# End of an attention batch: where the output product, the gate and the stores of the last batch stand

## The chip, the cores and the metric

One core of a Trainium2 chip runs the whole program: five engines (TensorE = PE, VectorE = DVE, ScalarE = ACT, GpSimd = POOL, SyncE = SP), each with its own instruction queue, 16 DMA engines, SBUF with 128 partitions, and PSUM with 8 banks of 128 x 512 fp32. Engines wait for each other on semaphores that the kernel writes by hand. The metric is the device time of one execution in microseconds (us), median over the runs; less is better.

## The reference

`x` is (8, 512, 512) fp32, that is 4096 tokens with D = 512. The function is

```
xn  = layernorm(x)
s   = softmax(q k^T / sqrt(32)) v  @ out_w.T + out_b      # 16 heads of 32, q, k, v = xn @ Wqkv.T + b
g   = silu(moe(xn) + shared_mlp(xn))                      # 32 experts, top 4 of 3 groups, capacity-bound
out = x + s * g
```

The part that matters here is the last line and the output product in `s`: for each batch of 512 tokens, the contexts of the 16 heads (512 x 512) times `out_w.T` (512 x 512), plus `out_b`, times the gate `g`, plus `x`.

## The kernel before

The program runs three stages one after the other: tokens (norm, router, shared network), experts, attention. The change lies in the attention stage, in its last group of heads.

**Precision.** Every fp32 product is made of three passes in the fp32r type: each operand is split in a high and a low part, and high x high, low x high and high x low are summed in PSUM. `ctx_hi`, `ctx_lo` hold the contexts, `w_hi`, `w_lo` the weights (columns 3D to 4D are `out_w.T`).

**Groups and slots.** There are B = 8 batches and G = 4 groups of GH = 4 heads for each, so 32 groups g = 4b + j and 128 heads ("units"). The last batch is b = 7; its last group is g = 31 (j = 3), and its last two heads are units 126 and 127. Each group has 2 GH = 8 slots s; a slot handles half a head (a `pair` of 128-key tiles). `over_groups` unrolls the first six groups, runs a hardware loop over the middle, and unrolls the last two groups, so the last group has code of its own wherever `has()` or `follows()` say so.

**One slot.** TensorE: `scores` (L1544, two matmuls of 512 columns into `sc`), `weigh_values` of the slot one head before (L1555, four matmuls into `pv`), `scores_for_max` for the next group (L1533, into `mx`), and, in some slots, parts of the projections or a part of the output product of the batch before (L1154, L1164, L1568). ScalarE: the exponentials into `probs` (L1280), in odd slots the high half `p_hi` (L1286), in even ones VectorE makes it (L1383). GpSimd: the low half `p_lo = probs - p_hi` (L1493), once a slot. `weigh_values` waits for `p_lo`; the next exponentials into a buffer wait for `p_lo` of one head before. When a head is through, ScalarE takes the logarithm of its sums (L1293) and copies a part (L1296), and VectorE adds the parts to `ctx_sum` (L1389). When a group's four heads are through: `invert` (L1300), `normalise` (L1395), `ctx_high` (L1304), `ctx_low_part` (L1399), which makes the context chunk c = j of the batch. In the last group there is no next group, so `scores_for_max` of it, the projections and the value products fall away: a slot has six matmuls of 512 columns and no more, besides slot 0's last pair for the maxima and slot 1's small transpose.

**The output product.** For all batches but the last it is done in the slots of the following batch, in eight parts (four token tiles tt times two column halves) of 12 matmuls of 256 columns, in one of the two `aux` banks. For the last batch nothing follows, so it stands behind the last group: the eight uses `t0` to `t7` (`TAIL`), in alternating `aux` banks:

```
pe.wait_ge(clo_done, G * (b + 1))          # out_product, tt == 0 and half == 0
pe.matmul(aux[bank][:, 0:W2], cp[:, k, tt * P:(tt + 1) * P], w[:, k, cols], ...)    # L1568, K chunks k, 3 passes
```

VectorE's `output` adds the bias in PSUM (L1406) and multiplies by the gate into SBUF (L1410); GpSimd's `result` adds `x` (L1499) once both halves of a tile are there. The x tiles lie in two buffers `xin[tt % 2]`: SyncE's `load_x` (L1219) for tt = 2 and 3 waits for the results of tt = 0 and 1 (`y_done`). One store of 1 MB writes the whole batch (L1270). SyncE's queue at the end is: load x tile 2, load x tile 3, store, wait.

Of the kernel before, what the change touches and what calls it, by code (L numbers as in the profile page):

```python
# [10 lines left out]
ALU = mybir.AluOpType  # L11
# [954 lines left out]
def attention_stage(nc, keep, mem, ident, low, w_hi, w_lo, xT_hi, xT_lo, qk_bias, v_bias, o_bias, xT, x, acc_rows, out,  # L966
# [69 lines left out]
    y_done = sem("c_y_done")  # L1036
    y_stored = sem("c_y_stored")

    x_v = x.rearrange("(b t p) d -> b p t d", p=P, t=TT)
    acc_v, acc2_v = (rows[0:T, :].rearrange("(b t p) d -> b p t d", p=P, t=TT) for rows in acc_rows)  # L1040
    out_v = out.rearrange("(b t p) d -> b p t d", p=P, t=TT)

    def rows(h, part):
# [7 lines left out]
    BANK = {"x0": 0, "max1": 0, "x1": 1, "x2": 0, "q": 1, "max0": 1, "k": 0, "x3": 1}  # L1051
    TAIL = tuple(f"t{n}" for n in range(2 * TT))
    BANK.update({use: (n + 1) % 2 for n, use in enumerate(TAIL)})
    PROLOGUE = (0, 1, 0, 1, 0, 1, 0, 1, 0, 1)
# [141 lines left out]
    def sync(sp):  # L1196
# [70 lines left out]
        for tt in (2, 3):  # L1267
            load_x(B - 1, tt)
        sp.wait_ge(y_done, TT * B)
        sp.dma_start(out_v[B - 1], gate[:]).then_inc(y_stored, 16)  # L1270
        sp.wait_ge(y_stored, 16 * B)
        sp.wait_ge(x_turned, 32 * B)

    def scalar(act):
# [96 lines left out]
        over_groups(act, step)  # L1371
        open_gate(B - 1)
        head_out(UNITS - 2, G * B - 1, 1, 2)
        head_out(UNITS - 1, G * B - 1, 1, 3)
        invert(G * B - 1, 1)
        ctx_high(G * B - 1, G - 1)

    def vector(dve):
# [106 lines left out]
        ctx_low_part(G * B - 1, G - 1)  # L1485
        for use in TAIL:
            tt, half = divmod(int(use[1:]), 2)
            output(B - 1, half, tt, BANK[use], made(B - 1, G - 1, use))

    def gpsimd(pool):  # L1490
# [4 lines left out]

        def result(b, tt, bank, read):
            pool.wait_ge(aux_read[bank], read)
            pool.wait_ge(xin_loaded[tt % 2], 16 * (2 * b + tt // 2 + 1))
            pool.tensor_tensor(gate[:, tt, :], gate[:, tt, :], xin[tt % 2][:], ALU.add).then_inc(y_done, 1)  # L1499

        def step(b, j):
            g = G * b + j
            for s in range(2 * GH):
                h, pair = divmod(s, 2)
                low_probs(GH * g + h, pair)
                if s == 2 and j == 3:
                    pool.wait_ge(acc_loaded, 16 * (b + 1))
                    pool.dma_start(gate[:], acc2_v[b], accum_op=ALU.add).then_inc(acc_added, 16)  # L1508
                if s in (1, 3) and j in (1, 2) and has(b, 1, "x0"):
                    use = f"x{s - 1}"  # L1510
                    result(b - 1, product(j, s - 1)[3], BANK[use], turn(b, j, use) + 1)

        over_groups(pool, step)
        for tt in range(TT):
            use = TAIL[2 * tt + 1]
            result(B - 1, tt, BANK[use], turn(B - 1, G - 1, use) + 1)

    def tensor(pe):
# [65 lines left out]
        yp_read(pe)  # L1584

        def step(b, j):
            g = G * b + j
# [12 lines left out]
            for s in range(2 * GH):  # L1600
# [13 lines left out]
                for a, use in enumerate("qk"):  # L1614
                    if s in (2 * a + 3, 2 * a + 4) and has(b, j, use):
                        if s == 3 and j == 2:
                            pe.wait_ge(x_turned, 32 * (b + 1))
                        turned_product(pe, a, (j + 2) % G, BANK[use], turn(b, j, use), s - 2 * a - 3)
                if s == 5 and has(b, j, "max0"):
                    turn_maxima(g + 1, 0, BANK["max0"], turn(b, j, "max0"))  # L1620

        over_groups(pe, step)
        for pair in range(NP):
            weigh_values(UNITS - 1, G - 1, GH - 1, pair)
        for use in TAIL:
            tt, half = divmod(int(use[1:]), 2)
            out_product(B - 1, half, tt, BANK[use], turn(B - 1, G - 1, use))

# [177 lines left out]
```

## Time and profile before

| what | value |
|---|---|
| median of 3 runs | 1567.78 us |
| lowest and highest | 1565.78 and 1568.0 us |
| profiled execution, its own time | 1567.78 us |
| its span, first to last instruction | 1566.0 us |
| TensorE busy, mean granted clock | 1460.6 us (93%), 0.979 |
| VectorE, ScalarE, GpSimd busy | 1028.1, 936.5, 974.3 us |

The profile is one execution on the chip. A busy share says how long an engine had something in it, not how near its peak it was; PEclk is the clock that TensorE was granted, as a share of full speed. The chain that ended last goes back from the last instruction, at each step to what released it. A releaser in brackets is the one that came last; the number ahead of it is the engine's idle time. Starts are counted from the span's start.

### The profile page before, as it was taken

How to read it: one execution, taken by the hardware profiler on the slowest of the kernel's cores; microseconds unless marked ns; L12 is line 12 of the kernel's file. 1: busy time of each engine (PE TensorE's matmuls, PEld its weight loads, DVE VectorE, ACT ScalarE, POOL GpSimd, SP SyncE). 2: the span in 40 equal slices, each digit the busy share in tenths (PEclk: the TensorE clock that was granted, in tenths of full speed). 3: DMA queues.
4: the chain of work that ended last, by engine and by line, in shares of the span. 5: the costliest groups of instructions: out<-in, count | busy, mean ns of one | idle time of the engine just before them, and what ended most of it. 6: DMA issues, size and time to landing. Idle time of an engine off the chain costs nothing.

```text
span 1566.0 us, 23435 instructions
## 1 busy us (share of the span) xinstructions
PE 1460.6 (93%) x7572; PEld 1168.3 (75%) x7572; DVE 1028.1 (66%) x1682; ACT 936.5 (60%) x1281; POOL 974.3 (62%) x590
## 2 busy tenths in 40 slices
PE   3999999989989999999999999999999999999975
PEld 2777877768778888766877777777778778777744
DVE  6766666612333222378888878788788887788782
ACT  3433434323444444367877877877778778778773
POOL 1444444463545655277777778688687787777783
PEclk9999999989999999999999999999999999999987
DMA  8345444617999998434636436356337246264442
GB/s 286 112 167 165 166 170 175 254 58 249 296 291 268 244 265 204 78 73 113 131 65 179 92 98 160 70 135 145 71 108 171 51 139 137 58 176 92 89 137 56
DMA packets 106318, 234.61 MB, mean 150 GB/s; under 512 B 19584, under 2 KB 20608, under 8 KB 101904
## 3 DMA queue, kind: packets, MB, share of 16 engines
q1 hardware_dynamic: 87296, 203.29, 44.7%
q0 software_dynamic: 18960, 30.52, 10.5%
q8 instruction: 36, 0.59, 0.2%
q14 instruction: 26, 0.21, 0.1%
HBM read 120.98 MB, written 61.97 MB: 117 GB/s over the span
## 4 chain that ended last, share of the span: by engine, by line
PE 68%; DVE 9%; DMA 7%; issue 7%; ACT 5%; POOL 3%; SPq 0%; POOLq 0%; DVEq 0%; ACTq 0%
PE pv L1555 11%; PE gu L617 11%; PE aux L1154 9%; PE mx L1533 6%; DMA xs<-xn_rows,tokens 6%; PE sc L1544 6%; PE aux L1164 5%; PE tp L647 5%; PE aux L1568 4%; PE yp L921 4%; DVE neg_max L1420 2%; ACT probs L1280 2%; POOL acc_rows L788 2%; DVE p_hi L1383 2%; PE gup L906 2%
## 5 line engine op out<-in xcount | busy, mean ns | idle before, releaser
L1493 POOL TENSOR_TENSOR p_lo<-probs,p_hi 128x1024 fp32r<-128x1024 f32 x256 | 619.4, 2420 | 215.5 <-DVE p_hi L1383 136.9
L1280 ACT ACTIVATE probs<-sc 128x1024 f32<-128x1024 f32 x256 | 262.0, 1024 | 112.2 <-PE sc L1544 107.8
L1420 DVE TENSOR_REDUCE neg_max<-mx 128x2 f32<-128x1024 f32 x256 | 311.1, 1215 | 11.3 <-PE mx L1533 9.4
L1555 PE MATMUL pv<-p_hi,v_cols 128*96 128x512 f32 x512 | 206.1, 403 | 6.8 <-POOL p_lo L1493 6.4
L1555 PE MATMUL pv<-p_lo,v_cols 128*96 128x512 f32 x512 | 204.4, 399 | 0.0
L1383 DVE CAST p_hi<-probs 128x1024 fp32r<-128x1024 f32 x144 | 130.5, 906 | 92.6 <-ACT probs L1280 85.8
L1533 PE MATMUL mx<-k_stack,q_stack 96*128 96x512 f32 x512 | 165.8, 405 | 15.7 <-DVE neg_max L1420 15.0
L1544 PE MATMUL sc<-q_stack,k_stack 98*128 98x512 f32 x512 | 167.9, 409 | 10.0 <-ACT probs L1280 7.7
L788 POOL DMA_INDIRECT acc_rows<-ys,tokens x64 | 93.8, 1466 | 128.0 <-ACT ys L852 108.3
L275 POOL DMA_INDIRECT slot_table<-entry,slot_no x128 | 127.5, 996 | 43.4 <-issue 43.4
L906 PEld LDWEIGHTS gup<-xt,raw_gu 128*128 128x128 f32 x1024 | 144.5, 198 | 5.7 <-issue 2.3
L906 PE MATMUL gup<-xt,raw_gu 128*128 128x160 f32 x1024 | 146.2, 301 | 1.8 <-ACT xt L817 1.8
L1533 PEld LDWEIGHTS mx<-k_stack,q_stack 96*128 96x128 f32 x512 | 93.4, 190 | 56.2 <-DVE neg_max L1420 28.2
L1286 ACT ACTIVATE p_hi<-probs 128x1024 fp32r<-128x1024 f32 x112 | 118.8, 1060 | 6.2 <-PE pv L1555 2.7
L1555 PEld LDWEIGHTS pv<-p_hi,v_cols 128*96 128x96 f32 x512 | 83.6, 163 | 43.8 <-POOL p_lo L1493 14.6
L1555 PEld LDWEIGHTS pv<-p_lo,v_cols 128*96 128x96 f32 x512 | 84.5, 165 | 35.9
L1544 PEld LDWEIGHTS sc<-q_stack,k_stack 98*128 98x128 f32 x512 | 86.4, 193 | 29.6 <-ACT probs L1280 11.3
L617 PE MATMUL gu<-xT_hi,sw_hi 128*128 128x512 f32 x256 | 103.7, 405 | 0.0
L617 PE MATMUL gu<-xT_lo,sw_hi 128*128 128x512 f32 x256 | 102.1, 399 | 0.0
L617 PE MATMUL gu<-xT_hi,sw_lo 128*128 128x512 f32 x256 | 102.1, 399 | 0.0
L1154 PE MATMUL aux<-xT_hi,w_hi 128*128 128x512 f32 x256 | 101.3, 396 | 0.3 <-DMA xT_lo<-xT 0.3
L1154 PE MATMUL aux<-xT_lo,w_hi 128*128 128x512 f32 x256 | 101.6, 397 | 0.0
(180 smaller groups left out, 3104.1 us busy)
## 6 DMA issues: line engine op xcount, KB each, us to landing
raw_gu<-in_W_gate_dram SPq DMA_DIRECT2D x32, 512.0 KB, 4.6
raw_gu<-in_W_up_dram SPq DMA_DIRECT2D x32, 512.0 KB, 6.2
raw_dn<-in_W_down_dram SPq DMA_DIRECT2D x32, 512.0 KB, 8.3
q_stack<-q_hi SPq DMA_DIRECT2D x128, 128.0 KB, 3.2
k_stack<-k_hi SPq DMA_DIRECT2D x128, 128.0 KB, 3.1
xT_hi<-xT SPq DMA_DIRECT2D x9, 1024.0 KB, 5.0
xT_lo<-xT SPq DMA_DIRECT2D x9, 1024.0 KB, 8.9
xin<-in_x_dram SPq DMA_DIRECT2D x8, 1024.0 KB, 8.6
```

The lines of the kernel that those rows point to most:

```text
L275: pool.indirect_dma_start(out=table, out_offset=bass.IndirectOffsetOnAxis(ap=slot_no[:, j:j + 1], axis=0), in_=entry[:, t, k, :], in_offse ...
L617: last = pe.matmul(gu[mt % 2][:, j, :], w[:, k, at:at + P], xt[:, k, :], start=(k == 0 and q == 0), stop=(k == KT - 1 and q == 2))
L788: pool.indirect_dma_start(out=acc_rows[e % 2], in_=ys[e % 2][:, h, :], in_offset=None, out_offset=bass.IndirectOffsetOnAxis(ap=tokens[:, h ...
L906: last = pe.matmul(gup[e % 2][:, it, j * CAP:(j + 1) * CAP], raw_gu[e % NW][:, j, k, at], xt[e % 2][:, k, :], start=(k == 0), stop=(k == K ...
L1154: last = pe.matmul(aux[bank][:], w[:, k, cols], xt[:, k, :], start=(k == 0 and q == 0), stop=(k == KT - 1 and q == 2))
L1280: act.activation(probs[pair][:], sc[:], ACT.Exp, scale=SCALE).then_inc(exp_done, 1)
L1383: dve.tensor_copy(p_hi[pair][:], probs[pair][:]).then_inc(phi_done[pair], 1)
L1420: dve.tensor_reduce(neg_max[h // 2][:, h % 2, 2 * tp:2 * tp + 2], mx[:], AX.X, ALU.max, negate=True).then_inc(mx_read, 1)
L1493: pool.tensor_tensor(p_lo[pair][:], probs[pair][:], p_hi[pair][:].bitcast(F32), ALU.subtract).then_inc(plo_done, 1)
L1533: last = pe.matmul(mx[:, n, :], stack[0][g2][0:K3, h, at], stack[1][g2][0:K3, h, :], start=True, stop=True)
L1544: last = pe.matmul(sc[:, n, :], stack[1][g2][:, h, at], stack[0][g2][:, h, :], start=True, stop=True)
L1555: last = pe.matmul(pv[h % 2][0:VW, :], v_cols[c // 2][:, 2 * pair + n, (c % 2) * 2 + h // 2, first:first + 3, :] .rearrange("p b d -> p (b ...
```

## The change

It does four things, all for the last batch. The eight `t` uses shrink to two (`t0`, `t1`), which only mark the turns of the `aux` banks. Four PSUM banks (both of `mx`, both of `aux`) become accumulators for the four token tiles, with all 512 columns: in the last group's slots 2 to 5 the products with context chunks 0 and 1 of tiles 0 to 3 are issued (six matmuls of 512 columns each), in slots 6 and 7 those with chunk 2 (two tiles each, six matmuls), and behind the last weighing those with chunk 3 (three matmuls a tile). TensorE waits for the context chunks and for the last readers of the banks. `open_gate` moves behind the last `ctx_high`. VectorE adds the bias and multiplies by the gate per tile, 512 columns wide, four times instead of eight. SyncE stores each tile by itself (256 KB) as soon as its `y_done` is there, behind the two x loads.

```diff
--- before.py
+++ after.py
@@ -1035,11 +1035,15 @@
     att_done = sem("c_att_done")
     y_done = sem("c_y_done")
     y_stored = sem("c_y_stored")
+    last_done = sem("c_last_done")
+    last_gated = sem("c_last_gated")
 
     x_v = x.rearrange("(b t p) d -> b p t d", p=P, t=TT)
     acc_v, acc2_v = (rows[0:T, :].rearrange("(b t p) d -> b p t d", p=P, t=TT) for rows in acc_rows)
     out_v = out.rearrange("(b t p) d -> b p t d", p=P, t=TT)
 
+    last_out = [mx[:, 0, :], mx[:, 1, :], aux[0][:], aux[1][:]]
+
     def rows(h, part):
 
         part = 2 - part if h % 2 else part
@@ -1049,8 +1053,11 @@
 
 
     BANK = {"x0": 0, "max1": 0, "x1": 1, "x2": 0, "q": 1, "max0": 1, "k": 0, "x3": 1}
-    TAIL = tuple(f"t{n}" for n in range(2 * TT))
-    BANK.update({use: (n + 1) % 2 for n, use in enumerate(TAIL)})
+    TAIL = ("t0", "t1")
+    BANK.update({"t0": 1, "t1": 0})
+
+    LAST_OUT = {2: ((0, (0, 1)),), 3: ((1, (0, 1)),), 4: ((2, (0, 1)),), 5: ((3, (0, 1)),),
+                6: ((0, (2,)), (1, (2,))), 7: ((2, (2,)), (3, (2,)))}
     PROLOGUE = (0, 1, 0, 1, 0, 1, 0, 1, 0, 1)
     SLOT_OF_X = {0: 0, 1: 1, 2: 2, 7: 3}
 
@@ -1266,9 +1273,10 @@
         over_groups(sp, step)
         for tt in (2, 3):
             load_x(B - 1, tt)
-        sp.wait_ge(y_done, TT * B)
-        sp.dma_start(out_v[B - 1], gate[:]).then_inc(y_stored, 16)
-        sp.wait_ge(y_stored, 16 * B)
+        for tt in range(TT):
+            sp.wait_ge(y_done, TT * (B - 1) + tt + 1)
+            sp.dma_start(out_v[B - 1, :, tt], gate[:, tt, :]).then_inc(y_stored, 16)
+        sp.wait_ge(y_stored, 16 * (B - 1 + TT))
         sp.wait_ge(x_turned, 32 * B)
 
     def scalar(act):
@@ -1369,11 +1377,11 @@
                     ctx_high(g - 1, (j - 1) % G)
 
         over_groups(act, step)
-        open_gate(B - 1)
         head_out(UNITS - 2, G * B - 1, 1, 2)
         head_out(UNITS - 1, G * B - 1, 1, 3)
         invert(G * B - 1, 1)
         ctx_high(G * B - 1, G - 1)
+        open_gate(B - 1)
 
     def vector(dve):
         def high_probs(unit, pair):
@@ -1483,9 +1491,13 @@
         head_out(UNITS - 1, G * B - 1, 3)
         normalise(G * B - 1, 1)
         ctx_low_part(G * B - 1, G - 1)
-        for use in TAIL:
-            tt, half = divmod(int(use[1:]), 2)
-            output(B - 1, half, tt, BANK[use], made(B - 1, G - 1, use))
+        for tt, at in enumerate(last_out):
+            dve.wait_ge(last_done, tt + 1)
+            dve.tensor_tensor(at, at, o_bias[:], ALU.add).then_inc(att_done, 1)
+            if tt == 0:
+                dve.wait_ge(gate_done, B)
+            dve.wait_ge(att_done, 2 * TT * (B - 1) + tt + 1)
+            dve.tensor_tensor(gate[:, tt, :], at, gate[:, tt, :], ALU.mult).then_inc(last_gated, 1)
 
     def gpsimd(pool):
         def low_probs(unit, pair):
@@ -1493,8 +1505,7 @@
             pool.tensor_tensor(p_lo[pair][:], probs[pair][:], p_hi[pair][:].bitcast(F32), ALU.subtract
                                ).then_inc(plo_done, 1)
 
-        def result(b, tt, bank, read):
-            pool.wait_ge(aux_read[bank], read)
+        def result(b, tt):
             pool.wait_ge(xin_loaded[tt % 2], 16 * (2 * b + tt // 2 + 1))
             pool.tensor_tensor(gate[:, tt, :], gate[:, tt, :], xin[tt % 2][:], ALU.add).then_inc(y_done, 1)
 
@@ -1508,12 +1519,13 @@
                     pool.dma_start(gate[:], acc2_v[b], accum_op=ALU.add).then_inc(acc_added, 16)
                 if s in (1, 3) and j in (1, 2) and has(b, 1, "x0"):
                     use = f"x{s - 1}"
-                    result(b - 1, product(j, s - 1)[3], BANK[use], turn(b, j, use) + 1)
+                    pool.wait_ge(aux_read[BANK[use]], turn(b, j, use) + 1)
+                    result(b - 1, product(j, s - 1)[3])
 
         over_groups(pool, step)
         for tt in range(TT):
-            use = TAIL[2 * tt + 1]
-            result(B - 1, tt, BANK[use], turn(B - 1, G - 1, use) + 1)
+            pool.wait_ge(last_gated, tt + 1)
+            result(B - 1, tt)
 
     def tensor(pe):
         def turn_maxima(g, pair, bank, free):
@@ -1582,6 +1594,12 @@
         v_product(pe, 1, 0, 1, 4)
         pe.wait_ge(ones_set, 4)
         yp_read(pe)
+
+        def last_product(tt, c):
+            for q, (cp, w) in enumerate(((ctx_hi, w_hi), (ctx_lo, w_hi), (ctx_hi, w_lo))):
+                last = pe.matmul(last_out[tt], cp[:, c, tt * P:(tt + 1) * P], w[:, c, 3 * D:4 * D],
+                                 start=(c == 0 and q == 0), stop=(c == G - 1 and q == 2))
+            return last
 
         def step(b, j):
             g = G * b + j
@@ -1616,15 +1634,27 @@
                         if s == 3 and j == 2:
                             pe.wait_ge(x_turned, 32 * (b + 1))
                         turned_product(pe, a, (j + 2) % G, BANK[use], turn(b, j, use), s - 2 * a - 3)
+                if not follows(b, j, 1):
+                    for tt, parts in LAST_OUT.get(s, ()):
+                        if parts[0] == 0:
+                            pe.wait_ge(clo_done, G * b + 2)
+                            if tt < 2:
+                                pe.wait_ge(mx_read, 2 * GH * (g + 1))
+                            else:
+                                pe.wait_ge(aux_read[tt - 2], turn(b, j, TAIL[3 - tt]))
+                        else:
+                            pe.wait_ge(clo_done, G * b + 3)
+                        for c in parts:
+                            last_product(tt, c)
                 if s == 5 and has(b, j, "max0"):
                     turn_maxima(g + 1, 0, BANK["max0"], turn(b, j, "max0"))
 
         over_groups(pe, step)
         for pair in range(NP):
             weigh_values(UNITS - 1, G - 1, GH - 1, pair)
-        for use in TAIL:
-            tt, half = divmod(int(use[1:]), 2)
-            out_product(B - 1, half, tt, BANK[use], turn(B - 1, G - 1, use))
+        pe.wait_ge(clo_done, G * B)
+        for tt in range(TT):
+            last_product(tt, G - 1).then_inc(last_done, 1)
 
     return Programs(sync, gpsimd, scalar, vector, tensor), Programs(None, ahead_gpsimd, ahead_scalar, ahead_vector, ahead_tensor)
 
```

## Rows read from the trace of the kernel before

**Rows 1.** the chain that ended last, 1525 to 1567: start us, us, what

```profile
1534.66 1.28 ACT L1323
1535.95 1.91 ACT gate L1323
...
1543.27 0.73 ACT ctx_hi L1304
...
1544.92 11.34 PE aux L1568 x72
```

**Rows 2.** timeline of the tail: start us, us, engine line op out<-in xcount [idle before <-releaser]

```profile
1540.40 0.58 ACT L1293 ACTIVATE norm<-pv 32x512 f32<-32x512 f32 x1
...
1544.92 0.55 PE L1568 MATMUL aux<-w_hi,ctx_hi 128*128 128x256 f32 x1 [5.77 <-DVE ctx_lo L1399]
...
1556.28 0.43 DVE L1406 TENSOR_TENSOR aux<-aux,o_bias 128x256 f32<-128x256 f32 x1 [0.53 <-PE aux L1568]
...
1556.75 0.42 DVE L1410 TENSOR_TENSOR gate<-aux,gate 128x256 f32<-128x256 f32 x1
...
1557.25 1.29 POOL L1499 TENSOR_TENSOR gate<-gate,x_in 128x512 f32<-128x512 f32 x1 [1.56 <-DVE gate L1410]
...
1561.38 0.40 SPq L1270 DMA_DIRECT2D out_dram<-gate  x1
```

**Rows 3.** stretches of 2 us: us, busy (x) by engine, PEclk, DMA, GB/s

```profile
1522.00:1524.00 2.00, 0.95 (x5) 0.40 (x3) 1.21 (x2) 1.74 (x3) 2.00 (x2) 0.83 0.21 17
...
1536.00:1538.00 2.00, 0.87 (x2) 0.67 (x3) 0.00 (x0) 1.98 (x2) 1.07 (x1) 0.74 0.00 0
...
1550.00:1552.00 2.00, 2.00 (x16) 2.00 (x16) 0.86 (x2) 0.00 (x0) 0.61 (x1) 0.85 0.00 0
```

**Rows 4.** timeline of the last group, its slots 2 to 7 and the last head

```profile
1516.89 0.40 PE L1555 MATMUL pv<-p_hi,v_cols 128*96 128x512 f32 x1
...
1517.12 0.39 PE L1555 MATMUL pv<-p_lo,v_cols 128*96 128x512 f32 x1
...
1517.47 0.73 PE L1544 MATMUL sc<-q_stack,k_stack 98*128 98x512 f32 x2
...
1520.25 1.06 ACT L1286 ACTIVATE p_hi<-probs 128x1024 fp32r<-128x1024 f32 x1
...
1522.41 2.83 POOL L1493 TENSOR_TENSOR p_lo<-probs,p_hi 128x1024 fp32r<-128x1024 f32 x1
...
1528.91 0.74 PE L1555 MATMUL pv<-p_hi,v_cols 128*96 128x512 f32 x1 [0.74 <-POOL p_lo L1493]
...
1531.03 0.70 DVE L1383 CAST p_hi<-probs 128x1024 fp32r<-128x1024 f32 x1 [3.92 <-PE pv L1555]
...
1534.72 2.35 POOL L1493 TENSOR_TENSOR p_lo<-probs,p_hi 128x1024 fp32r<-128x1024 f32 x1 [0.54 <-ACT p_hi L1286]
...
1537.13 0.74 PE L1555 MATMUL pv<-p_hi,v_cols 128*96 128x512 f32 x1 [1.72 <-POOL p_lo L1493]
...
1537.67 0.63 PE L1555 MATMUL pv<-p_lo,v_cols 128*96 128x512 f32 x1
...
1538.09 0.63 PE L1555 MATMUL pv<-p_hi,v_cols 128*96 128x512 f32 x1
```

**Rows 5.** timeline, GpSimd and VectorE in slots 0 and 1 of the last group

```profile
1508.57 4.73 POOL L1493 TENSOR_TENSOR p_lo<-probs,p_hi 128x1024 fp32r<-128x1024 f32 x2 [0.63 <-DVE p_hi L1383]
...
1512.27 1.58 DVE L1383 CAST p_hi<-probs 128x1024 fp32r<-128x1024 f32 x1 [0.59 <-PE pv L1555]
```

**Rows 6.** groups by line and shape on VectorE: xcount | busy us, mean ns

```profile
L526 DVE TENSOR_TENSOR hid<-silu_g,gu 128x512 f32<-128x512 f32 x32 | 21.9, 686 | 50.0 <-ACT silu_g L328 49.5
```

**Rows 7.** DMA: the x loads' line L1219, and issues after 1495 us

```profile
L1219 SPq DMA_DIRECT2D x_in<-in_x_dram x32: 327/347/438, 750.6 to 1555.7; - x32
...
DMA to landing us min/median/max: 2.5/2.8/4.3
...
out_dram<-gate SPq DMA_DIRECT2D x2, 1024.0 KB, 4.2
```

## The prediction

> **What bounds the kernel now.** I read the chain of waits over the last 40 us first [rows 1]. It runs through ScalarE's gate (table load 1.28, Silu 1.91, table load back 1.28), through the last two heads' context arithmetic, through 96 matmuls of the output product (72 of them in one piece of 11.34), and ends in a bias add, a gate multiply, GpSimd's residual add and the store. Next I read the timeline of the tail [rows 2]: from the first output matmul at 1544.92 to the span's end at 1566.0 there are 21.08 us. Then the granted clock by 2 us stretches [rows 3]: a stretch with 0.83 holds a fall from full (2.4 GHz) to half clock (1.2 GHz) two thirds through, at 1523.3; the other stretches of the same view give a rise at 1533.5, a fall again at 1536.96 and, through the 0.85, a rise at 1550.6, so the first parts of the output product ran at half clock. Last I read the slots of the last group [rows 4]: what ends TensorE's waits there is GpSimd's subtraction (2.4 us each), so TensorE has room.
>
> The profiled execution took 1567.78, which is also the median of the three runs; the span is 1566.0, so 1.78 lies around it. All sums below are in span time, and a time of two digits ahead of the point is short for one with 15 ahead of it (21.5 is 1521.5).
>
> **Step 1, the product inside the slots.** 36 matmuls of 512 columns, six in each of slots 2 to 7. At full clock two matmuls of that width start 0.23 apart (1516.89, 1517.12), so six take 1.39; at half clock 0.42 apart (1537.67, 1538.09), 2.55 [rows 4]. They are put behind the slot's weighing of values and thus ahead of the next slot's scores.
> - Slot 2: TensorE would be free at 1517.35 and its next scores started at 1517.47 [rows 4]; now at 1518.74, done at 1519.47. ScalarE's exponentials started at 1519.19, so they are 0.3 late. The high half made from them is wanted by GpSimd at 1522.41 and was ready at 1521.31 [rows 4]. Hidden.
> - Slot 3: scores 4 start at 21.5 instead of 20.36 and are done at 22.2; ScalarE took them up at 22.87. Slot 4: scores 5 at 24.3 instead of 23.92, done before 25.33, where GpSimd released the exponentials. Slot 5: scores 6 at 27.6, done at 28.2, taken up at 28.95. All hidden.
> - Slot 6: weighing starts at 28.91, set by GpSimd; at full clock it is issued by 29.83, six matmuls to 31.2, scores 7 done at 31.85, where before, at half clock, it was 31.78. Slot 7: six matmuls end at 33.97, ahead of GpSimd's release at 34.18.
> So step 1 costs nothing, its cover being GpSimd's eight subtractions. With that cover gone it would cost 6 x 1.39 = 8.3, as much as the tail gives back.
> The added waits find their semaphores set: the maxima bank was read by 1514.98, the contexts of the batch's first two groups are over 10 us old, that of the third is complete at 1525.80 and wanted at 1529.8. Behind TensorE's wait stand the next scores, so a late one would hold every engine.
>
> What the extra work gives: TensorE is busier just where the clock fell, at 1523.3, after a stretch of 2 us with 1.00 of matmuls; with six more matmuls per slot I take it as full to the end of the group. DVE's copy in slot 6 could then start at 30.1 instead of 31.03 [rows 4]. But a DVE operation from SBUF alone that starts during a subtraction of GpSimd ends 0.55 behind it (1512.27 + 1.58 = 1513.85, GpSimd's end 1513.30 [rows 5]), so it ends at 31.73 as before and GpSimd's seventh subtraction ends at 34.18 as before. ScalarE's last high half waited for slot 7's weighing (to 1533.59); it is now done at 32.85, the exponentials at 32.92, the half at 34.0, and GpSimd goes on without its gap of 0.54 [rows 4]: last subtraction ends at 36.55 instead of 37.07. Gain 0.5. The last weighing then takes 1.17 at full clock, as the one of 34.23 did, or 2.02 at half, as the one of 37.13 (0.54 to its second matmul, 0.42, 0.42, and 0.63 for the last) [rows 4]. TensorE has idled 1.5 us by then (before: 1.7 and the clock fell just ahead of it) after more work, so I take full: done at 37.77. The bound on the other side is 38.62.
>
> **Step 2, the gate behind the last context.** Without it ScalarE does the last head but one at 34.0 to 35.3, beside GpSimd, and the last head's logarithm starts when the weighing is done, 37.81 instead of 1540.40 [rows 2]: 2.6 earlier, including the gain above. From that logarithm to the first output matmul lie 4.52 (1544.92 - 1540.40) [rows 2], unchanged: it starts at **1542.33**, called P. The gate now starts 0.91 ahead of P (the high half of the context ends at 1544.00 [rows 1]) and takes 0.01 + 1.28 + 0.01 + 1.91: open at P + 2.3. The table load back has nobody behind it.
> The Silu began 0.01 us behind the end of its table load (1534.66 + 1.28, then 1535.95) [rows 1], so I price a switch at 1.28. The Trainium skill (ScalarE: Activation LUTs, What ACT_TABLE_LOAD costs) gives a drain of about 1.38 with every switch, 2.66 in all; by it the gate would open at P + 3.7 and everything behind come 1.3 later. No drain stands in these rows.
>
> **Step 3, the tail.** TensorE has idled 4.6 us at P, so half clock, as after 5.8 us before [rows 2, 3]. Tile 0, three matmuls: 0.54 + 0.42 + 0.63, DVE starts at P + 1.66. The full-width bias add was not there before: nearest are the half-width add at 0.43 [rows 2], which bounds it by 0.43 and 0.86, and a 128x512 product with one operand in PSUM at 0.686 [rows 6]; I take 0.70. The multiply likewise, with 0.04 between two as now. Tile 0: add to P + 2.36, gate open at 2.3, multiply 2.40 to 3.10. TensorE needs 1.28 a tile, DVE 1.48, so DVE sets the pace: multiplies end at 3.10, 4.58, 6.06, 7.54.
> GpSimd starts 0.08 behind and takes 1.28 [rows 2]: tile 0 ends at 4.46, tile 1 at 5.94. Now the x loads decide, which before were hidden: tile 3's x goes into tile 1's buffer, so it is issued at 5.97, takes 0.35 to issue and 2.7 to land, a little under the median of 2.8 [rows 7] (landing counts from the issue's end: 1561.38 + 0.40 + 4.2 is the span's end). It lands at 9.0. Tile 2's x, issued at 4.49, lands at 7.5, ahead of which DVE's multiply is done, and that tile ends at 8.9. Tile 3's add runs 9.05 to 10.33. Store issued by 10.77. A 256 KB store isn't in the trace: the 1 MB store landed in 4.2, and 0.75 MB less at 390 GB/s (1 MB in the 2.7 us in which its data moved) makes 2.2; loads of this size took 2.5 to 4.3 [rows 7]. I take 2.5, nearer the size-corrected store. End at **P + 13.3** instead of P + 21.1. SyncE: stores 0 and 1 stand behind the second x load, ready by then; their data may share the engines with it, 0 to 0.65 us (256 KB at that rate).
>
> **Sum.** 1566.0 - 2.6 - 7.8 = 1555.6 span; with 1.78, **1557.4 us**, 10.4 less. Bounds: last weighing at half clock +0.85; last x load at 4.3, +1.6; store -0.3 to +1.8; contention +0.65; add between 0.43 and 0.86, -0.4 to +0.2, since the loads, not DVE, decide later; runs of the same kernel lie within 1565.78 and 1568.0.
>
> **Rivals.**
> (a) *The clock still falls at 1523.3.* For: it is granted in steps, and fell in this group before. Against: TensorE then has about 1.4 us more work in each slot. From slot 4 a slot is 12 matmuls x 0.42 = 5.1 and bounds the group: last weighing ends at 44.4, +6.6, **1564.0**.
> (b) *Half clock from slot 2 on*: this is the side slower than before. The slot's 12 matmuls at 5.1 us each, five slots from 1519.96 on, then the two last weighings, end at 1549.3, 11.5 later than I say: **1568.9**. It decides if the fall comes ahead of slot 3; before, all of 1508 to 1523 was granted full clock, with less work.
> (c) *The scores' delay is passed on.* The 1.3 of slot 2 reaches GpSimd through the exponentials and isn't caught up: **1558.7**. Against: GpSimd has 1.1 of slack at 1522.41.
> (d) *Every table switch drains*: **1558.7**. Against: the 0.01 above.
> (e) *The x loads don't bind*, landing within 1.3 of their issue beside otherwise idle queues: then GpSimd goes at DVE's pace and tile 3 starts at P + 7.62 instead of 9.05: **1556.0**. Against: the quickest of 32 loads took 2.5 [rows 7].
>
> **Chances.** Forecast 0.68, (a) 0.09, (b) 0.03, (c) 0.12, (d) 0.04, (e) 0.04. A measurement can tell 0.2%, 3.1 us, from no change: (b), and (a) with its upper bounds added, are within it; (b) with a slow load and store is beyond it. Faster 0.93, same 0.05, slower 0.02. The range reaches from (e) with a run of the low side, 1554.8, over (c), (d) and the forecast with its upper bounds to 1561.3; it leaves out (a) and (b).
>
> **What would show it.** Step 1: slots 2 to 7 keep their GpSimd spacing and full clock through 1536; scores start behind six output matmuls. DVE's copy in slot 6 is long, about 1.6. Step 2: no ScalarE gap ahead of the last head but one; the Silu lies beside the last matmuls. Step 3: GpSimd's adds for tiles 2 and 3 wait for DMA, not for DVE, and the last store is some 3 us. Wrong would be: slots of 5 us, a TensorE wait at an output matmul in a slot, or GpSimd's last add released by DVE.

## The result, and the profile after

| | median, us | lowest to highest | runs |
|---|---|---|---|
| before, in the same measurement | 1566.78 | 1563.41 to 1568.0 | 4 |
| changed | 1553.22 | 1552.91 to 1554.62 | 4 |

The ratio is 0.9919, 95% interval 0.9901 to 0.9936: faster by 10.0 to 15.5 us. I had said 1557.4, at least 1554.8; the time came out 1.6 us under that end. The profiled execution took 1553.0 with a span of 1551.3.

The two profiles must first be laid on one another at a point ahead of every edited instruction. I take GpSimd's first `p_lo` of the last group (unit 124, slot 0). In before it is this row of the timeline:

```profile
1513.93 4.72 POOL L1493 TENSOR_TENSOR p_lo<-probs,p_hi 128x1024 fp32r<-128x1024 f32 x2 [0.63 <-DVE p_hi L1383]
```

and in the changed kernel the first of these rows of the chain that ended last (start, duration, what):

```profile
1510.23 2.37 POOL p_lo L1505
...
1526.59 1.59 DVE p_hi L1391
...
1528.25 2.31 POOL p_lo L1505
...
1530.61 2.36 POOL p_lo L1505
...
1544.44 3.04 DMA x_in<-in_x_dram
...
1547.59 1.29 POOLq L1677
```

From that point to the end before took 1566.0 - 1513.93 = 52.1 us, the changed kernel 1551.3 - 1510.23 = 41.1: **11.0 less**, against 10.4 forecast. The other 3.7 us of the 14.7 between the spans had been gained at 1510.23 already, where nothing is edited. So the reading falls in two: an edited part that went much as worked out (0.6 more gained), and a difference from somewhere else.

**The edited part.** The slots, in the timeline of the changed kernel:

```profile
1514.81 0.39 PE L1600 MATMUL mx<-w_lo,ctx_hi 128*128 128x512 f32 x1
...
1515.04 0.63 PE L1556 MATMUL sc<-q_stack,k_stack 98*128 98x512 f32 x2
...
1525.32 0.47 PE L1567 MATMUL pv<-p_hi,v_cols 128*96 128x512 f32 x1 [0.61 <-POOL p_lo L1505]
...
1526.59 1.58 DVE L1391 CAST p_hi<-probs 128x1024 fp32r<-128x1024 f32 x1 [3.09 <-PE pv L1567]
...
1528.25 4.72 POOL L1505 TENSOR_TENSOR p_lo<-probs,p_hi 128x1024 fp32r<-128x1024 f32 x2 [0.63 <-DVE p_hi L1391]
...
1533.03 0.48 PE L1567 MATMUL pv<-p_hi,v_cols 128*96 128x512 f32 x1 [1.15 <-POOL p_lo L1505]
```

Scores start 0.23 behind the sixth output matmul, and in slot 6 TensorE still waits 0.61 for GpSimd. VectorE's copy at 1526.59 is 1.58 long instead of the 0.70 of [rows 4]: it starts during a subtraction of GpSimd and ends 0.56 behind it, as [rows 5]. GpSimd's last two subtractions stand back to back (x2, 4.72), where [rows 4] had a gap of 0.54. The granted clock, by stretches of 2 us of the changed kernel (the column ahead of the last two is PEclk):

```profile
1522.00:1524.00 2.00, 2.00 (x10) 1.59 (x9) 1.47 (x3) 1.81 (x2) 1.13 (x1) 1.00 1.06 182
...
1534.00:1536.00 2.00, 0.21 (x1) 0.00 (x0) 0.53 (x1) 1.69 (x3) 0.00 (x0) 0.95 0.00 0
1536.00:1538.00 2.00, 0.00 (x0) 0.00 (x0) 1.11 (x3) 0.99 (x2) 0.00 (x0) 0.50 0.00 0
```

It stays full (1.00 in every stretch from 1506 to 1534) through the slots and the last weighing; against [rows 3] the falls at 1523.3 and ahead of the last weighing are gone. The tail:

```profile
1534.24 0.58 ACT L1301 ACTIVATE norm<-pv 32x512 f32<-32x512 f32 x1 [2.51 <-PE pv L1567]
...
1537.73 1.28 ACT L1331 ACT_TABLE_LOAD   x1
...
1538.56 0.80 PE L1600 MATMUL mx<-w_hi,ctx_hi 128*128 128x512 f32 x1 [4.35 <-DVE ctx_lo L1407]
...
1539.03 1.91 ACT L1331 ACTIVATE gate<-gate 128x2048 f32<-128x2048 f32 x1
...
1540.24 0.70 DVE L1496 TENSOR_TENSOR mx<-mx,o_bias 128x512 f32<-128x512 f32 x1 [1.74 <-PE mx L1600]
...
1541.05 0.69 DVE L1500 TENSOR_TENSOR gate<-mx,gate 128x512 f32<-128x512 f32 x1
...
1541.82 2.60 POOL L1510 TENSOR_TENSOR gate<-gate,x_in 128x512 f32<-128x512 f32 x2 [8.85 <-DVE gate L1500]
...
1543.13 1.64 SPq L1226 DMA_DIRECT2D x_in<-in_x_dram  x2
...
1544.82 4.42 SPq L1278 DMA_DIRECT2D out_dram<-gate  x4
1545.04 0.69 DVE L1500 TENSOR_TENSOR gate<-aux,gate 128x512 f32<-128x512 f32 x1
1545.77 1.26 POOL L1510 TENSOR_TENSOR gate<-gate,x_in 128x512 f32<-128x512 f32 x1 [1.35 <-DVE gate L1500]
1547.62 1.26 POOL L1510 TENSOR_TENSOR gate<-gate,x_in 128x512 f32<-128x512 f32 x1 [0.59 <-DMA x_in<-in_x_dram]
```

The reader is to see ScalarE's logarithm waiting for the weighing and not for the gate; the gate's Silu and the first bias add both ending at 1540.94, just ahead of the first multiply; and the last add released by the x load at 1547.48, 1.8 us after VectorE's last multiply had ended (1545.73). The add of tile 2 is put down to VectorE by the view, but the multiply of tile 2 had ended at 1544.40; what came in between is its x load, issued at 1543.13. In the profiles of the same kernel taken later, a_again and a_third, the view itself puts the waits of this add (1.29 and 1.46) down to the DMA of x.

**The other part** lies ahead of the attention stage, whose first `p_lo` came 4.0 us earlier; I looked in the experts stage, whose code is the same. Stretches of 10 us there, before and then changed (TensorE's busy time and matmuls come first, PEclk is the column ahead of the last two):

```profile
400.00:410.00 10.00, 10.00 (x56) 8.14 (x55) 2.20 (x3) 4.22 (x7) 3.93 (x4) 0.83 0.89 256
...
430.00:440.00 10.00, 8.30 (x49) 7.03 (x48) 3.45 (x5) 4.45 (x8) 4.89 (x4) 0.89 1.05 336
```

```profile
400.00:410.00 10.00, 10.00 (x65) 8.64 (x65) 2.22 (x4) 4.92 (x9) 5.03 (x6) 1.00 1.01 305
...
430.00:440.00 10.00, 8.27 (x54) 7.12 (x53) 3.44 (x5) 4.63 (x8) 5.53 (x5) 1.00 1.06 326
```

In before TensorE's clock fell to half in these stretches, in the changed kernel it didn't (it fell in others, 380:390 and 420:430, where before's fell in the first too). TensorE was busy for all of the first stretch in both, and got 65 matmuls through instead of 56. The first `p_lo` of the attention stage then came at 664.6 us instead of 668.6. Adding up 10 us x (1 - PEclk) over the stretches from 370 to 660 gives 8.5 us in before and 5.1 in the changed kernel, 3.4 apart; and TensorE's matmuls waited 18.7 and 17.4 us for gathered rows there, 1.3 apart.

### The profile page after: what moved, and what is told of

Its sections match the earlier page's. It is cut to its first block, busy times and chain, and to the rows that moved or that the text cites. A ratio compares the mean times of both kernels' runs of the same rounds, so it can differ in the third digit from the quotient of the medians.

```text
span 1551.3 us, 23337 instructions
## 1 busy us (share of the span) xinstructions
PE 1453.1 (94%) x7524; PEld 1163.1 (75%) x7524; DVE 1028.0 (66%) x1674; ACT 936.1 (60%) x1281; POOL 974.9 (63%) x590
## 3 DMA queue, kind: packets, MB, share of 16 engines
q0 software_dynamic: 18960, 30.52, 10.4%
## 4 chain that ended last, share of the span: by engine, by line
PE 68%; DVE 9%; issue 8%; DMA 7%; ACT 4%; POOL 3%; POOLq 0%; DVEq 0%; SPq 0%; ACTq 0%
PE pv L1567 11%; PE gu L617 10%; PE aux L1161 10%; PE mx L1545 7%; PE sc L1556 6%; DMA xs<-xn_rows,tokens 6%; PE aux L1171 6%; PE tp L647 5%; PE aux L1580 4%; PE yp L921 4%; DVE neg_max L1428 2%; PE gup L906 2%; DVE p_hi L1391 2%; ACT probs L1288 2%; POOL acc_rows L788 2%
## 5 line engine op out<-in xcount | busy, mean ns | idle before, releaser
L1567 PEld LDWEIGHTS pv<-p_hi,v_cols 128*96 128x96 f32 x512 | 82.8, 162 | 39.5 <-POOL p_lo L1505 10.3
```

What stands on the lines that cost most here:

```text
L1567: last = pe.matmul(pv[h % 2][0:VW, :], v_cols[c // 2][:, 2 * pair + n, (c % 2) * 2 + h // 2, first:first + 3, :] .rearrange("p b d -> p (b ...
```

## The experiments

Two theories of the 3.7 us: a draw, that is chance (the falls of the clock in the experts stage differ between executions of one kernel), or the changed program itself. And the account of the edited part, term by term. Two marks are used: A is the first `p_lo` of the attention stage, L the first of the last group, both ahead of every edit but that of fill; "L to end" is the edited part alone. P is the first matmul of the output product behind the last weighing. Each row is one profile, and beside it the timed runs.

| kernel | A | L | span | L to end | median of timed runs, range (n) | before there | ratio, 95% |
|---|---|---|---|---|---|---|---|
| before | 668.6 | 1513.93 | 1566.0 | 52.1 | as above | | |
| b_again | 668.2 | 1513.59 | 1565.4 | 51.8 | 1567.4, 1563.5 to 1570.3 (12) | 1566.0 | 0.999 to 1.003 |
| sem_only | 666.2 | 1511.32 | 1562.3 | 51.0 | 1564.9, 1560.5 to 1571.9 (12) | 1566.6 | 0.998 to 1.002 |
| gate_only | 667.8 | 1512.89 | 1563.2 | 50.3 | 1563.4, 1558.7 to 1569.0 (12) | 1566.0 | 0.997 to 1.001 |
| changed | 664.6 | 1510.23 | 1551.3 | 41.1 | as above | | |
| a_again | 666.0 | 1511.35 | 1552.4 | 41.1 | 1554.1, 1551.3 to 1557.9 (7) | 1566.0 | 0.991 to 0.996 |
| a_third | 670.3 | 1515.78 | 1557.0 | 41.2 | 1559.3, 1555.2 to 1564.9 (10) | 1567.8 | 0.992 to 0.996 |
| gate_old | 664.9 | 1509.85 | 1553.1 | 43.3 | 1558.2, 1549.4 to 1562.6 (12) | 1566.0 | 0.993 to 0.997 |
| tail_all | 661.6 | 1506.54 | 1554.6 | 48.1 | 1562.8, 1556.0 to 1567.8 (12) | 1566.6 | 0.995 to 0.999 |
| one_store | 672.0 | 1516.94 | 1559.8 | 42.9 | 1561.6, 1554.4 to 1565.8 (12) | 1567.8 | 0.994 to 0.997 |
| warm | 668.0 | 1513.59 | 1554.6 | 41.0 | 1556.6, 1554.6 to 1559.9 (6) | 1567.8 | 0.991 to 0.995 |
| x_early | 665.9 | 1511.08 | 1550.5 | 39.4 | 1552.3, 1551.4 to 1556.5 (6) | 1566.6 | 0.988 to 0.994 |
| all_three | 665.5 | 1510.77 | 1549.6 | 38.8 | 1551.6, 1546.4 to 1553.4 (6) | 1566.6 | 0.987 to 0.992 |
| fill | 679.9 | 1525.00 | 1566.2 | 41.2 | 1568.6, 1567.9 to 1569.6 (11) | 1566.6 | 1.001 to 1.003 |

With the changed tail the column "L to end" repeats within 0.2 (changed, a_again, a_third and fill: 41.1 to 41.2). With the old tail it does so within 1.1 (52.1, 51.8 and 51.0): L to P repeats there within 0.2 (30.8 to 31.0), but under the longer product behind P the clock rose 5.7, 5.4 and 3.1 us behind P, and P to the end took 21.1, 21.0 and 20.0. The timed runs of one kernel scatter by up to 15 us. So "L to end" is the one to read for the terms, and against before's kind L to P.

**Before and changed once more (b_again, a_again, later a_third).** No edit.

> The kernel before, unchanged, once more. The changed kernel's profile was already 3.9 us ahead of the one of before where the last group begins, ahead of every edited instruction; the edited part gave another 10.8. Theory 1 (draw): TensorE's clock falls in the experts stage a number of times that differs from execution to execution, in both kernels alike. Then this profile's attention stage may begin up to 4 us apart from that of the first profile of before (first p_lo there at about 698 us), and its runs scatter over some 4 us, 1563 to 1568. Theory 2 (systematic): the changed program makes the experts stage shorter. Then this profile has four falls between 370 and 470 us again and the stage begins within 0.3 us of the first one, and the runs stay at 1566 to 1568.

> The changed kernel, unchanged, once more. Theory 1 (draw): its runs scatter over some 4 us as well, some at 1555 to 1557, and the medians over many runs are 10.5 to 11.5 apart. Theory 2 (systematic): all runs stay within 1552.5 to 1555, two falls between 370 and 470 us again, medians 13 to 15 apart. The last group and tail take as in the first profile in either case: last group's first scores to the end about 10.8 us less than before.

The 30 runs of before in that measurement lie between 1559.45 and 1574.19, far wider than the 1565.78 to 1568.0 that I had worked with, and A moved by 0.4 in before and by 1.4 in the changed kernel (the first A of before is 668.6; the "698" above was misread). But the medians lay 12.0 apart, between what the two theories had said, and A of the first changed kernels lay below that of every kernel of before's kind. So one difference of the programs was tried, and the changed kernel a third time.

**sem_only**: two unused semaphores in before.

```
+    spare = [sem(f"c_spare{i}") for i in range(2)]
```

> The kernel before with two more semaphores taken beside the attention stage's, which nobody uses; the changed kernel takes two as well, ahead of the experts stage's own. So far the attention stage's first p_lo came at 668.6, 668.2 and 667.8 us in kernels without them and at 664.6, 666.0 and 664.9 with them. Theory 1 (draw): this one lies anywhere from 664 to 669, with runs like before's, ratio within 0.998 to 1.002. Theory 2 (systematic, by the semaphores' numbers): it lies at 664.5 to 666 and the runs are some 2 to 3 us below before.

A was 666.2, between the groups, and the ratio is 1: the semaphores' numbers do nothing that can be measured. "L to end" is 51.0, 0.8 to 1.1 less than before's two, though nothing in that part was edited; the clock rose sooner under the output product there, a draw as well.

> The changed kernel a third time, for the draw. If only the draw of the experts stage lies beyond the 10.7 us that the attention stage gives in the profiles, its median lies at 1554 to 1557 and its attention stage takes 886.2 to 887.0 from its first p_lo; if the changed program has an advantage of its own in the experts stage, the median is 1552 to 1554.5 once more and that stage's first p_lo comes below 666.1.

A was 670.3 and the median 1559.3, above what either theory had said and 8.5 below before; from A to the end it took 886.7, as said (886.2 to 887.0). With one_store (672.0) and warm (668.0) the changed kernels' A now surround those of before (666.2 to 668.6). The second theory has fallen as the cause of the 3.7 us. A small advantage isn't excluded: the mean A is 666.5 in the nine profiles with the changed program or a variant of its tail, 667.7 in the four of before's kind.

**fill**: what makes the scatter? Matmuls of no use ahead of TensorE's waits for gathered rows in the experts stage of the changed kernel.

```
-            pe.wait_ge(gathered[e % NX], 32 * (e // NX + 1))
             if e > 0:
                 pe.wait_ge(x_copied, e)
+                for _ in range(6):
+                    pe.matmul(tpe[:, 0, 0:P], ident[:], ident[:], start=True, stop=True)
+            pe.wait_ge(gathered[e % NX], 32 * (e // NX + 1))
```

> The changed kernel with six small matmuls without use (identity by identity, 128x128) ahead of each wait of TensorE for gathered rows in the experts stage, 31 times. In nine profiles out of all so far the stage's clock fell two to seven times beyond 370 us, and the first p_lo of the attention stage lay between 661.6 and 672.0 us. Theory A (the falls make the scatter): TensorE stays at full clock there, the first p_lo comes at or before 662, the timed runs lie within 4 us of each other and the median is under 1552. Theory B (the gathers' own timing makes the scatter and the falls only follow): the falls go but the start stays at 664 or later and the runs scatter over 6 us or more. If the added work lies on the stage's path, it is later by up to 31 x 6 x 0.1 = 19 us, with scatter telling the two apart all the same.

The stretches of fill, and A as "first and last start" of the line of `p_lo`:

```profile
400.00:410.00 10.00, 10.00 (x71) 9.06 (x70) 2.21 (x3) 3.81 (x6) 5.51 (x5) 1.00 0.98 290
410.00:420.00 10.00, 10.00 (x73) 9.06 (x72) 3.54 (x5) 5.08 (x8) 5.32 (x5) 1.00 1.03 307
```

```profile
L1507 POOL TENSOR_TENSOR p_lo<-probs,p_hi x256: 2362/2399/2933, 679.9 to 1545.4; 128x1024 fp32r<-128x1024 f32 x128
```

Full clock in every stretch of the stage that I read from 370 on, and eleven runs within 1.7 us of each other, where before's fifteen beside them spread over 8.7. The added work lies on the path, so the kernel is slower, and A (679.9) and the median (1568.6) missed theory A's 662 and 1552. The filling also took away two things at once. In the changed kernel TensorE waits for the gathered rows, here from 370 to 480 us (total, times, longest):

```profile
PEld tpe L894 <- DMA xs<-xn_rows,tokens: 10.0, 7, 2.0
PE tpe L894 <- DMA xs<-xn_rows,tokens: 8.3, 6, 1.8
```

In fill that view has no such row: the filling covers the waits as well. So the scatter goes when waits and falls go together, and fill can't tell theory A (the falls) from a part of B (the gathers' own timing). The other 13 profiles suggest that both count. The time lost to the clock from 370 to 660 us, added up as above, runs from 3.4 us (tail_all, A 661.6) to 10.3 (b_again, A 668.2), and A goes with it (correlation 0.81). With the same 6.8 us lost, A was 664.9 in gate_old and 668.0 in warm, whose waits for gathered rows were 18.5 and 20.7 us. Whether the full clock alone, without the filling, would start the next stage by 662 isn't shown.

**gate_only** and **gate_old**: the gate moved alone, and everything but the gate.

```
         over_groups(act, step)
+        open_gate(B - 1)
         head_out(UNITS - 2, G * B - 1, 1, 2)
...
         ctx_high(G * B - 1, G - 1)
-        open_gate(B - 1)
```

This is gate_old against the changed kernel; gate_only is the same move the other way, against before.

> The kernel before with the gate moved behind the last context and nothing else. My account: the last head's logarithm starts when its weighing is done (39.2 on the scale of the first profile) instead of 40.40, so 1.2 us less than before in the tail; the gate is open 2.3 us after the first output matmul, ahead of the first multiply at 3.5. Rival (every table switch drains, 1.38 more): the gate opens at 3.7, the first multiply waits 0.2, and 1.0 us less remains; the profile then shows a gap between table load and Silu.

> The changed kernel with the gate back ahead of the last two heads. My account: table load, Silu and table load (4.5 us) stand on ScalarE from 1530.5, the last head but one ends at 36.2 and the last head's logarithm starts there instead of 34.24: 1.9 to 2.1 us more than the changed kernel. Rival: the position is worth nothing beside the product in the slots, since the first multiply no longer waits for the gate: under 0.5 more.

For gate_only L to end was 50.3 against 52.1, 51.8 and 51.0; what the move gives is read from L to P, where the clock's rise plays no part: 29.7 against 30.8 to 31.0, that is 1.2 to 1.3 less (1.2 said). For gate_old L to end was 43.3 against 41.1, 2.2 more (1.9 to 2.1 said), and L to P 30.5 against 28.3. In gate_old's timeline the last but one head's logarithm stands right behind the table load, and the last head's (1535.89) queues behind it:

```profile
1533.37 1.28 ACT L1332 ACT_TABLE_LOAD   x1
...
1534.67 0.59 ACT L1301 ACTIVATE norm<-pv 32x512 f32<-32x512 f32 x1
...
1535.89 0.58 ACT L1301 ACTIVATE norm<-pv 32x512 f32<-32x512 f32 x1
```

And in gate_only the last head's logarithm waits for the weighing, and the Silu began at once behind its load, 0.02:

```profile
1538.14 0.58 ACT L1293 ACTIVATE norm<-pv 32x512 f32<-32x512 f32 x1 [3.33 <-PE pv L1555]
...
1540.89 0.72 ACT L1304 ACTIVATE ctx_hi<-norm,v_bias 128x512 fp32r<-128x512 f32 x1 [1.03 <-DVE norm L1395]
1541.63 1.28 ACT L1323 ACT_TABLE_LOAD   x1
1542.93 1.91 ACT L1323 ACTIVATE gate<-gate 128x2048 f32<-128x2048 f32 x1
```

The rows show no stall between load and Silu, nor ahead of the load (the operation before it ended at 1541.61). The drain of 1.38 that the Trainium skill adds to a switch of tables (ScalarE: Activation LUTs, "What ACT_TABLE_LOAD costs") isn't there. The timed runs can't tell what this move gives (the interval of gate_only holds 1).

**tail_all**: the slots empty.

```
-                if not follows(b, j, 1):
+                if False:
...
         for tt in range(TT):
+            for c in range(G - 1):
+                last_product(tt, c)
             last_product(tt, G - 1).then_inc(last_done, 1)
```

> The changed kernel with nothing of the last output product in the slots: all 48 matmuls of 512 columns behind the last weighing, tile by tile; gate, banks and stores as changed. My account: the slots gave 36 matmuls for nothing and kept the clock up. From the first output matmul to the end 19 us instead of 12.7, the last weighing at half clock and p_lo a little later, another 1: from the stage's first p_lo to the end 894 us instead of 886.5. The p_lo spacing in slots 2 to 6 stays as in the changed kernel. Rival: the product in the slots delayed the last group (the scores behind it), so p_lo numbers 249 to 256 come earlier here by over 1 us and only 5 us more remain.

7.0 more than the changed kernel. The first output matmul came 29.6 behind L instead of 28.3, and from it to the end 18.5 instead of 12.7. From A to the end it took 893.0 (894 said). The last weighing ran at half clock:

```profile
1529.73 0.74 PE L1567 MATMUL pv<-p_hi,v_cols 128*96 128x512 f32 x1 [1.71 <-POOL p_lo L1505]
1530.27 0.63 PE L1567 MATMUL pv<-p_lo,v_cols 128*96 128x512 f32 x1
```

The last `p_lo` started at 1527.3, 20.8 behind L, against 20.4 in the changed kernel: the product in the slots delayed nothing, `p_lo` came 0.4 sooner with it. The rival is out.

**one_store**: one store of 1 MB.

```
-        for tt in range(TT):
-            sp.wait_ge(y_done, TT * (B - 1) + tt + 1)
-            sp.dma_start(out_v[B - 1, :, tt], gate[:, tt, :]).then_inc(y_stored, 16)
+        sp.wait_ge(y_done, TT * B)
+        sp.dma_start(out_v[B - 1], gate[:]).then_inc(y_stored, 16)
```

> The changed kernel with one store of 1 MB at the end instead of four of 256 KB. My account: the last tile's data alone took 2.05 us from issue to landing, the whole 4.2, so 2.1 to 2.3 us more than the changed kernel from the stage's first p_lo to the end (888.7). The third tile's x load has no stores beside it then, so the last add may come up to 0.4 earlier. Rival: the stores cost each other what they save, no difference.

```profile
1549.84 1.63 SPq L1226 DMA_DIRECT2D x_in<-in_x_dram  x2
...
1552.60 2.57 POOL L1509 TENSOR_TENSOR gate<-gate,x_in 128x512 f32<-128x512 f32 x2 [1.48 <-DMA x_in<-in_x_dram]
1555.20 0.40 SPq L1277 DMA_DIRECT2D out_dram<-gate  x1
```

1.8 more. The larger store costs 2.1 (1559.8 - 1555.60 = 4.2 to landing, against 1551.3 - 1549.24 = 2.1), and some 0.3 came back: the last two adds stand back to back here, so without stores beside it the second x load no longer ended the wait, and the store went out 10.3 behind P instead of 10.7. I had said 888.7 from A to the end and it took 887.8, only 1.1 more than the changed kernel's 886.7, as A to L, unedited, was 0.7 shorter than there. So L is the better mark.

**x_early**, **warm**, **all_three**: the x loads ahead of time, the clock kept up, and both with the gate in two parts.

```
# x_early: in sync's step; both x loads at the end fall away, and GpSimd adds from qk_lo
+            if j == 3 and isinstance(b, int) and b == B - 1:
+                for i in range(2):
+                    sp.wait_ge(stacked[i], 16 * 6 * G * B)
+                for i in range(2):
+                    sp.dma_start(qk_lo[i][:], x_v[b, :, 2 + i]).then_inc(last_loaded[i], 16)
...
# warm: ahead of the last product
+        pe.wait_ge(exp_done, 2 * UNITS)
+        for _ in range(16):
+            pe.matmul(sc[:, 0, :], w_hi[:, 0, 0:P], w_hi[:, 0, 0:S], start=True, stop=True)
...
# all_three: both, and in place of open_gate
+        act.wait_ge(acc_added, 16 * B)
+        act.activation(gate[:, 0, :], gate[:, 0, :], ACT.Silu).then_inc(gate_done, 1)
+        act.activation(gate[:, 1:TT, :], gate[:, 1:TT, :], ACT.Silu).then_inc(gate_done, 1)
```

> The changed kernel with x tiles 2 and 3 of the last batch loaded ahead of time, in the last group, into the two tiles that held the low parts of q and k, free by then. My account: GpSimd's adds for tiles 2 and 3 now follow VectorE's multiplies at 1.3 us a tile instead of the loads; the last one starts at 7.2 us behind the first output matmul instead of 9.06, so 1.8 us less than the changed kernel. Rival: the loads were no bound, under 0.4 less.

> The changed kernel with 16 matmuls without use between the last weighing and the last product, alone. My account: tile 0 is ready 0.8 us earlier, but the gate opens 2.4 us behind the first output matmul whatever the clock, and the x loads follow the first two adds, so under 0.3 us less. Rival: the half clock at the last product was a bound, 0.8 less.

> The changed kernel with the early x loads, 16 matmuls without use between the last weighing and the last product (into the scores' bank), and the gate opened in two parts, tile 0 first. My account: TensorE keeps full clock, so a tile's three matmuls take 0.7 instead of 1.28 and the first bias add starts 0.8 earlier; then VectorE's 1.33 a tile sets the pace. 2.4 to 2.8 us less than the changed kernel. Rival: the clock falls all the same (matmuls of one shape in one bank), then as x_early, 1.8.

x_early: 39.4, 1.7 less (1.8 said); GpSimd's adds of tiles 2 and 3 follow VectorE:

```profile
1545.32 1.26 POOL L1536 TENSOR_TENSOR gate<-gate,q_lo 128x512 f32<-128x512 f32 x1
1546.65 1.26 POOL L1536 TENSOR_TENSOR gate<-gate,k_lo 128x512 f32<-128x512 f32 x1
```

warm: 41.0, 0.1 less. The bias add starts 1.0 behind the first output matmul instead of 1.68, and VectorE then waits for the gate:

```profile
1541.93 0.50 PE L1600 MATMUL mx<-w_hi,ctx_hi 128*128 128x512 f32 x1 [0.72 <-DVE ctx_lo L1407]
...
1542.93 0.70 DVE L1496 TENSOR_TENSOR mx<-mx,o_bias 128x512 f32<-128x512 f32 x1 [1.05 <-PE mx L1600]
...
1544.36 0.69 DVE L1500 TENSOR_TENSOR gate<-mx,gate 128x512 f32<-128x512 f32 x1 [0.72 <-ACT gate L1331]
```

all_three: 38.8, 2.2 less than the changed kernel, a little under the 2.4 to 2.8 that I had said; the first bias add came 0.7 sooner behind P, the last add 0.6 sooner than in x_early. By its ratio it is 0.8 to 1.3% below before. It is the quickest tried from L to the end; the timed runs don't tell it from x_early (0.6 to 1.2%).

## Why the prediction missed, point by point

**The failed step** is in "Bounds": "runs of the same kernel lie within 1565.78 and 1568.0". Three runs were taken for the scatter of the kernel. It is several times that: 1559.45 to 1574.19 in 30 runs. The lower end of the range, 1554.8, took 1.2 us off rival (e) for a run of the low side, and lies 2.6 under the forecast. The profiled execution shows what went past it. It took 1553.0 where 1557.4 was forecast: 3.7 of these 4.4 us lay ahead of L, where nothing was edited and no term of the sum stood, and 0.6 in the edited part. The sum's mechanism held, and the edited part alone would have stayed inside the range.

The range didn't follow its own bounds either: the lowest of the three runs lies 2.0 under their median, which would have put its lower end at 1554.0, still above the 1553.22 measured; and the upper bounds of the forecast add up to 5.1, to 1562.5 and not 1561.3.

The trace of before held a sign, in a stage that I didn't read: in 400:410 TensorE was busy throughout and got 56 matmuls through where the changed kernel, at full clock, got 65, some 1.4 us of work by that count (an estimate). That the changed order itself didn't take the 3.7 us is shown by a_third and one_store (A at 670.3 and 672.0). That the difference between the two profiles goes with the clock's falls (3.4 us) and the waits for gathered rows (1.3 us), a rough account of the 4.0 us at A, is read from the traces; fill shows that with both gone the scatter goes, and not which of them makes it. Why they differ from one execution to the next stays open.

In the three measurements the changed kernel was 13.6, 12.0 and 8.5 us below before. The first, with four runs of each, gave 10.0 to 15.5 as its interval, which leaves the third out: so few runs understate the scatter. Over all 21 runs of the changed kernel the mean is 1556.7, over all 105 of before 1566.6: 9.9 less, where 10.4 was forecast and the edited part gives 9.8 to 11.0 in the profiles. These means are over different chips, so they are a check and no measurement.

The terms, as measured from L (before 26.47 to the logarithm, 30.99 to the first output matmul P):

- **Step 1** held: the product in the slots was hidden, the clock stayed full, VectorE's copy stayed long, GpSimd gained 0.4 (0.5 said), the last weighing ran at full clock. tail_all shows that emptying the slots costs 7.0.
- **Step 2** held: the logarithm came 2.5 earlier (2.6 said) and P 2.7. I had the way from logarithm to P "unchanged" at 4.52; it was 4.32: 0.11 since the last head's `ctx_low` no longer queues behind the last but one's sum, and 0.09 since the first matmul started 0.06 behind the low part of the context instead of 0.15, which I can't explain. The switch of tables went without a drain; rival (d) is out, in this trace and in gate_only's.
- **Step 3** was 0.6 too long: P to end 12.7 instead of 13.3. The last store landed in 2.1, not 2.5 (the size-corrected 2.2 was right). VectorE took 1.33 a tile, not 1.48, as the next bias add starts ahead of the multiply's end, but this was off the path, as the x loads decided: last add at P + 9.06, said 9.05. one_store prices the split at 1.8 and x_early the loads at 1.7.
- Rivals (a) and (b) are out by the clock rows, (c) by the last `p_lo`, (e) by the 0.59 wait for x and by x_early. That the draw could be as large as a rival was missing from the list.

## What to carry to other kernels

Lay two profiles on one another at an instruction ahead of the edit before any difference is explained; what lies ahead of it belongs to the draw or to the program, and only repeated profiles tell which. Take the scatter from many runs, not from three. For work at a kernel's end, move what depends on early data into slots where another engine is the bound (here GpSimd), and then go down the tail again: here each wait that went (gate, then TensorE) uncovered the next one (x loads, GpSimd, store). An engine kept busy can hold its clock for the chain behind it, but count that only where a later wait doesn't swallow it: in warm the bias add came 0.7 sooner and the end 0.1.

## What the runs showed of the hardware that wasn't expected

- TensorE's clock falls in the experts stage at different places in each execution, though in the stretches read the engine is busy for 7 to 10 us of 10; A came anywhere from 661.6 to 672.0 us. With its waits filled (fill) the clock stayed full and the runs lay within 1.7 us. In the attention stage, from A to L, all fourteen profiles agree within 0.7 us (844.9 to 845.6).
- A 256 KB store landed 2.1 us behind its issue as the last of four, and one of 1 MB in 4.2, but the x loads beside four stores came a little later: 2.6 us from issue to landing (median of two) in one_store, 2.7 to 2.9 in the six profiles that differ from it by the stores and lack neither x load (changed, a_again, a_third, gate_old, warm, fill), and the last two adds were back to back without the stores.
- VectorE's next operation can start about 0.1 us ahead of the end of the one before in the records (multiply 1541.05 + 0.69, next add 1541.65).
